# A first attention stage rebuilt around one narrow PSUM bank

## What was changed

The two wide slots take scores alone (and the first batch's context and x). The 512 columns of the second `pv` bank become one narrow bank, `bank`, for keys, values in four parts, some context, x, norms and output; the queries go through `pv` ahead of the weighted values. ScalarE writes the high part straight from PSUM and VectorE the low part, which frees the bank. Parts that have to lie on the other half of the partitions are moved there by SBUF-to-SBUF transfers, 12 per pair. The keys of odd pairs are computed in halves over two steps. Norms are turned once per pair; the null key's share is collected over a batch, turned once, and multiplied with the null value's output in the last product. GpSimd keeps the weight splits, cut in pieces.

```diff
+    FRONT = {"even": {1: "Q'"}, "odd": {1: "Q'"}, "turn": {1: "Q'"}, "final": {},
+             "last": {0: "C2", 1: "C4", 2: "C5", 3: "C7"}}
+    BACK = {"even": {0: ("K0'",), 1: ("V0",), 2: ("K1'",), 3: ("V1",), 5: ("V2",), 6: ("V3",)},
+            "odd": {0: ("K0a",), 1: ("K0'",), 2: ("K1a",), 3: ("K1'",)},
...
+    MIDDLE = {"turn": "C1", "last": "Z", "final": "Z"}
...
+        pv = es.enter_context(nc.psum_tensor("a_pv", [P, 2, HALF], F32))
+        bank = es.enter_context(nc.psum_tensor("a_bank", [P, 512], F32))
...
+            def pack_keys(pair, par, half, n):
+
+                cols = slice(half * 512, (half + 1) * 512)
+                sp.wait_ge(k_hi, pair * 2 + (half + 1))
+                for e in range(2):
+                    own = slice(e * DH, (e + 1) * DH)
+                    sp.dma_start(kst[par][e][own, cols].bitcast(F32), kh[own, cols].bitcast(F32)).then_inc(k_packed, 16)
+                sp.wait_ge(bank_free, n + 1)
+                for e in range(2):
+                    own, other = slice(e * DH, (e + 1) * DH), slice((1 - e) * DH, (2 - e) * DH)
+                    sp.dma_start(kst[par][e][other, cols].bitcast(F32), kl[own, cols].bitcast(F32)).then_inc(k_packed, 16)
...
+            def scores(where, pair, par, s, low=None):
 
                 t, e = s // 2, s % 2
                 if s == 0:
+                    pe.wait_ge(*low)
+                    pe.wait_ge(k_packed, pair * 128 + 128)
+                    pe.wait_ge(q_packed, pair * 64 + 64)
...
-            def spread_norms(at, h):
-
-                pe.wait_ge(r_done, at.half(h) * 3 + 3)
-                pe.wait_ge(tb_free[0], at.bank0_norm(h))
-                out = tb[0][:, :].rearrange("p (w q) -> p w q", w=2)
-                for w in range(2):
-                    for t in range(2):
-                        src = rmat[:, h, w, 2 * t:2 * t + 2, :].rearrange("p e d -> p (e d)")
-                        mm = nc.tensor.transpose(out[:, w, t * P:(t + 1) * P], src, ident[:, :])
...
+            def spread_norms(at):
+
+                pe.wait_ge(r_spread, at.pair() + 1)
+                out = narrow(at.narrow("R"))
+                for t in range(QT):
+                    mm = nc.tensor.transpose(out[:, t * P:(t + 1) * P], rmat[:, t, :, :].rearrange("p e d -> p (e d)"),
+                                             ident[:, :])
...
+                    mm = nc.tensor.matmul(out[:, i * D:(i + 1) * D], shareT[:, t * P:(t + 1) * P], null_out[:, :],
+                                          start=False, stop=True)
...
                 for s in range(STEPS):
                     if s < 6:
+                        scores(at.wide(s + 2), None, at.par, s + 2)
                     elif not at.last:
+                        scores(at.wide(s + 2), nxt, 1 - at.par, s - 6, (front_free, at.front(1) + 1))
+                    if s in FRONT[at.kind]:
+                        front(at, s)
                     transposes(at, s)
                     if s >= 4:
                         weighted_values(at, 0, s - 4)
...
+                    for name in BACK[at.kind].get(s, ()):
+                        filler(at, name)
                 for quarter in range(4):
                     weighted_values(at, 1, quarter)
+                    if quarter == 1 and at.kind in MIDDLE:
+                        filler(at, MIDDLE[at.kind])
+                spread_norms(at)
...
+            def keys_high(n, pair, half):
+                src = narrow(n)
+                if half == 0:
+                    act.wait_ge(k_packed, pair * 128)
+                nc.scalar.copy(kh[:, half * 512:(half + 1) * 512], src[:, 0:512]).then_inc(k_hi, 1)
...
+            def keys_low(pair, half):
+                dve.wait_ge(k_hi, pair * 2 + half + 1)
+                if half == 0:
+                    dve.wait_ge(k_packed, pair * 128)
+                own = slice(half * 512, (half + 1) * 512)
+                nc.vector.tensor_tensor(kl[:, own], bank[:, 0:512], kh[:, own].bitcast(F32), ALU.subtract
+                                        ).then_inc(bank_free, 1)
```

More of the change, by code:

```diff
@@ L84, in __init__ @@
             self.par = odd
-            self.names = ((LAST if self.more else FINAL) if self.last else ODD) if odd else EVEN
+            if last_quad:
+                self.kind = ("last" if self.more else "final") if odd else ("turn" if not final else "even")
+            else:
+                self.kind = "odd" if odd else "even"
         def even(self):
@@ L92, in next_quad, with narrow, front, narrow_before @@
             return (0 if self.last_quad else self.q + 1), self.b * QUADS + (self.q + 1)
[L94 to L102, removed]
+        def narrow(self, name):
+            n = len(HEAD) + (len(ORDER[self.even().kind]) if self.odd else 0) + ORDER[self.kind].index(name)
+            return self.b * PER_BATCH + self.q * PER_QUAD + n
+        def front(self, s):
+            return self.b * FRONTS + self.q * 2 + (self.odd + list(FRONT[self.kind]).index(s))
+        def narrow_before(self, name):
+            return self.b * PER_BATCH + (len(HEAD) - len(ORDER["last"]) + ORDER["last"].index(name))
+        def wide(self, s):
+            return (self.odd * STEPS + s) % 2, (self.b * (PAIRS * STEPS // 2) + self.q * STEPS
+                                                + ((self.odd * STEPS + s) // 2 + WIDE_BEFORE[(self.odd * STEPS + s) % 2]))
         def pair(self, plus=0):
@@ L110, in step, with head_wide @@
             return self.b * (PAIRS * STEPS) + self.q * (2 * STEPS) + (self.odd * STEPS + s)
[L112 to L129, removed]
+    def head_wide(n):
         return n % 2, n // 2
@@ L280, in _ @@
             load_kq(1, P)
+            for half in range(2):
+                pack_keys(0, 0, half, half)
+            pack_queries(0, 0, bank_free, HEAD.index("Q'"))
             def body(at):
@@ L297, in body @@
                     residual(at.b)
-                    if not at.final:
+                    if at.more:
                         for g in range(2, 4):
+                            sp.wait_ge(bank_full, (at.even().narrow("C1") if g == 2 else at.narrow("C3")) + 1)
                             load_context(at.b + 1, g)
+                if at.more:
+                    nxt = at.pair(1)
+                    pack_keys(nxt, 1 - at.par, 0, at.narrow("K0'"))
+                    if not at.last:
+                        pack_queries(nxt, 1 - at.par, front_free, at.front(1))
+                    pack_keys(nxt, 1 - at.par, 1, at.narrow("K1'"))
+                    if at.last:
+                        pack_queries(nxt, 1 - at.par, bank_free, at.narrow("Q'"))
             all_pairs(sp, body)
@@ L332, in split_weights_v @@
                 alone(pool)
[L333 to L352, removed]
+                split(wv_raw, wv, wv_split, quad * 2, [slice(c, c + 1) for c in range(CC)])
             def root(i, count):
@@ L381, in body @@
             def body(at):
[L382 to L386, removed]
                 if not (at.last_quad and at.final):
-                    split_weights_kq(at.pair(2))
                     if at.last_quad and not at.odd:
                         root(0, at.b + 1)
+                    pool.wait_ge(bank_full, at.narrow("K1'") + 1)
@@ L392, in body @@
+                    alone(pool)
+                    split_weights_k(at.pair(2))
+                    if at.last:
+                        pool.wait_ge(bank_full, at.narrow("Q'") + 1)
+                    else:
+                        pool.wait_ge(front_full, at.front(1) + 1)
+                    alone(pool)
+                    split_weights_q(at.pair(2))
+                if at.after_batch:
+                    root(1, at.b - 1)
+                if not (at.last_quad and at.final):
                     if not at.odd:
-                        i, n = at.slot("V1")
@@ L405, in _, with narrow @@
         def _(pe):
[L406 to L409, removed]
+            def narrow(n):
+                pe.wait_ge(bank_free, n)
+                return bank
             def three(out, a, b, start, stop):
@@ new lines, in context_tile, with front @@
+            def context_tile(b, j, out, full):
+                g, t = j // 2, j % 2
+                pe.wait_ge(ctx_loaded[g % 2], b * 32 + (g // 2 * 16 + 16))
+                for c in range(CC):
+                    mm = nc.tensor.transpose(out[:, c * P:(c + 1) * P], ctx_in[g % 2][:, t, c * P:(c + 1) * P], ident[:, :])
+                mm.then_inc(full, 1)
+            def front(at, s):
+                pe.wait_ge(norm_done, at.pair())
+                pe.wait_ge(front_free, at.front(s))
+                out, name = pv[:, :, :].rearrange("p h q -> p (h q)"), FRONT[at.kind][s]
+                if name[0] == "C":
+                    context_tile(at.b + 1, int(name[1]), out, front_full)
+                else:
+                    queries(out, front_full, at.pair(1))
@@ new lines, in x_tile, with keys @@
+            def x_tile(n, b, c):
+                pe.wait_ge(xn_done, b + 1)
```

(195 more changed lines are left out.)

475 lines of the change are left out of this document (205 added, 270 removed), and 2 rows, old and new, of the table BACK.

## The computation

```python
def _L0_xattn_ref(x, context, Wq, Wkv, null_kv, Wout, ln_scale, ln_bias):
    # x (8,512,256) after a layernorm, context (8,1024,512), 16 heads of 64
    q = _split_heads(jnp.einsum('bnd,df->bnf', x, Wq))
    k, v = jnp.split(jnp.einsum('bmc,cf->bmf', context, Wkv), 2, axis=-1)
    k, v = (_split_heads(k), _split_heads(v))
    k = jnp.concatenate((nk, k), axis=-2)      # nk, nv: null_kv, one more key and value
    v = jnp.concatenate((nv, v), axis=-2)
    attn = jax.nn.softmax(jnp.einsum('bhid,bhjd->bhij', q * scale, k), axis=-1)
    out = jnp.einsum('bhij,bhjd->bhid', attn, v)
    out = jnp.einsum('bnf,fd->bnd', out.transpose(0, 2, 1, 3).reshape(b, -1, INNER), Wout)
    ...                                        # layernorm of out, times ln_scale, plus ln_bias
```

## The kernel as it stood

| what | value |
|---|---|
| time of one launch, median | 3966.02 us |
| time of the profiled execution | 3957.04 us |
| its span | 3955.2 us |
| busy over the span: TensorE, VectorE, ScalarE, GpSimd | 3515.9, 2597.7, 1794.2, 1284.8 us |
| window 1000 to 1300 us, busy: TensorE, VectorE, ScalarE, GpSimd | 282.40, 194.05, 137.39, 90.87 us |
| granted TensorE clock, eight windows of 300 us, 100 to 2500 us | 0.96 to 0.99 of full speed |
| VectorE key subtraction, L742, 64x1024 | 128 of them, 1977 ns each |
| transfer of keys of 128 KB from SBUF to SBUF in a later stage | 2.4 us from issue to landing |

### Its profile

One profiled execution on the slowest core, in us unless ns is written; L12 is line 12 of the kernel. 1 busy time (PEld: TensorE's weight loads), 2 busy tenths in 40 slices (PEclk: granted clock), 3 DMA queues, 4 the chain that ended last, 5 costly groups with the idle time before them and its releaser, 6 DMA issues. The chain is left out here.

```text
span 3955.2 us, 63086 instructions
## 1 busy us (share of the span) xinstructions
PE 3515.9 (89%) x21874; PEld 2564.1 (65%) x21874; DVE 2597.7 (66%) x4956; ACT 1794.2 (45%) x2730; POOL 1284.8 (32%) x1079
## 2 busy tenths in 40 slices
PE   7999999999999999999999999999355599999688
PEld 6777777777777777777777777777233344444377
DVE  5666767576576757657665666766489687787344
ACT  3444445344444534434443444445145266666322
POOL 3322422332242233223223322321110355555532
PEclk8999999999999999999999999999699699999899
DMA  2000001000100100010110011000111554543111
GB/s 78 24 29 30 18 30 35 15 24 29 36 18 30 35 15 24 29 36 14 34 35 15 16 37 35 14 29 1 64 54 43 147 132 110 132 126 78 42 43 32
DMA packets 200165, 174.81 MB, mean 44 GB/s; under 512 B 21600, under 2 KB 177632, under 8 KB 199904
## 3 DMA queue, kind: packets, MB, share of 16 engines
q1 hardware_dynamic: 199328, 170.64, 15.1%
q10 hardware_dynamic: 576, 0.79, 0.1%
HBM read 116.86 MB, written 16.78 MB: 34 GB/s over the span
## 5 line engine op out<-in xcount | busy, mean ns | idle before, releaser
L716 DVE CUSTOM_DVE_ANT_0 a_scored<-a_slot,a_zero 128x1024 f32<-128x1024 f32 x512 | 626.6, 1224 | 664.8 <-PE a_slot L486 638.2
L637 ACT ACTIVATE a_probs<-a_scored,a_bias 128x1024 f32<-128x1024 f32 x512 | 591.2, 1155 | 489.4 <-DVE a_bias L720 488.8
L497 PE MATMUL a_tb<-a_ident,a_probs 128*128 128x128 f32 x4096 | 559.3, 279 | 89.6 <-DVE a_pt L726 77.3
L497 PEld LDWEIGHTS a_tb<-a_ident,a_probs 128*128 128x128 f32 x4096 | 487.8, 144 | 183.5 <-DVE a_pt L726 89.7
L340 POOL TENSOR_SCALAR a_kst<-a_k_raw 128x1024 fp32r<-128x1024 f32 x128 | 132.3, 1051 | 1237.6 <-ACT a_k_raw L619 1237.6
L513 PE MATMUL a_pv<-a_pt,a_v 128*64 128x256 f32 x4096 | 528.4, 396 | 2.7 <-issue 2.7
L1515 POOL TENSOR_TENSOR c_ps<-c_pT 128x512 f32<-128x512 f32 x256 | 322.0, 1288 | 259.7 <-ACT c_pT L1701 259.7
L643 ACT COPY a_pt<-a_tb 128x512 f32<-128x512 f32 x512 | 298.4, 583 | 217.0 <-PE a_tb L497 215.5
L1805 DVE CUSTOM_DVE_ANT_0 c_plain<-c_slot,c_penalty 128x1024 f32<-128x1024 f32 x256 | 306.7, 1221 | 109.5 <-PE c_slot L1567 107.6
L1701 ACT ACTIVATE c_pT<-c_slot,c_pen_key 128x1024 f32<-128x1024 f32 x256 | 284.8, 1114 | 206.6 <-PE c_slot L1612 203.4
L513 PEld LDWEIGHTS a_pv<-a_pt,a_v 128*64 128x64 f32 x4096 | 273.5, 139 | 161.7 <-issue 65.4
(11 more groups left out here) (233 smaller groups left out, 6765.7 us busy)
## 6 DMA issues: line engine op xcount, KB each, us to landing
a_ctx_in<-in_ctx SPq DMA_DIRECT2D x32, 512.0 KB, 4.4
a_wk_raw<-in_L_xattn_Wkv SPq DMA_DIRECT2D x64, 256.0 KB, 2.7
a_wv_raw<-in_L_xattn_Wkv SPq DMA_DIRECT2D x32, 512.0 KB, 4.0
c_kT<-c_kh SPq DMA_DIRECT2D x128, 128.0 KB, 2.4
a_wq_raw<-in_L_xattn_Wq SPq DMA_DIRECT2D x64, 128.0 KB, 2.4
c_k_in<-in_ctx SPq DMA_DIRECT2D x16, 512.0 KB, 4.2
c_kT<-c_kl SPq DMA_DIRECT2D x64, 128.0 KB, 2.4
c_v<-in_ctx SPq DMA_DIRECT2D x16, 512.0 KB, 3.8
```

The lines of the kernel that those rows point to most:

```text
L497: mm = nc.tensor.transpose(tb[k][:, j * P:(j + 1) * P], p[s % 2][:, m:m + P], ident[:, :])
L637: nc.scalar.activation(p[s % 2][:, :], scored[s % 2][:, :], ACT.Exp, bias=bias[:, s:s + 1], scale=SCALE, accum_out=dsum[:, s:s + 1]).then_ ...
L716: nc.vector.tensor_tensor_reduce(scored[s % 2][:, :], src[:, :], zero[:, 0:1].to_broadcast([P, M]), 1.0, LEAST, ALU.add, ALU.max, rowmax[: ...
```

## Timing with the edit

The kernel now needs 5.0% less time.

The rebuilt kernel takes 3766.06 us (3763.19 to 3767.56, 4 runs) beside 3965.84 us before: a ratio of 0.9496, 95% interval 0.9479 to 0.9512, so 200 us less. The profiled execution of after has a span of 3763.3 us.

What follows compares the result with a forecast made beforehand. TensorE was taken to bound the rebuilt stage. Savings of 95 us idle, 38 us clock and 40 us norm turns, minus 8 us null terms, gave 165 us, so 3800 us, between 3715 and 3900.

Steps and rivals of the forecast that it cites:

- What bounds the stage: In the rebuilt stage: TensorE bounds it, idle for only about 151 us between 100 and 2750 us.
- The step that named the cause: At the second transpose bank, 76.5 us of waits: VectorE's long key subtractions (1977 ns each) wait for GpSimd and go.
- Idle time: TensorE's waits between 100 and 2750 us: 95 of about 151 us saved.
- The clock: TensorE's granted clock over the stage, mean 0.975, falling after idle stretches: worth about 66 us, 38 taken as saved.
- Norms: TensorE's norm turns, 80.2 us for 492 transposes: half disappear, saving 40 us.
- Null terms: Null terms in the output: added work of perhaps 8 us.
- The feared narrow bank and late transfers: Turn of each pair: TensorE stalls some 3 us twice, clock falls, 640 us lost, about 4350 us; slower given 0.10.
- Stalls half as long: Milder case of the narrow-bank and late-transfer stalls of TensorE: about 4050 us.

## Afterwards

### Why the prediction was right, and which terms were not

The time was forecast at 3800 us in a range of 3715 to 3900, and is 3766: 200 us gained, 166 forecast.

**The main cause.** The largest single part of the gain comes from a hold between two engines. In the kernel before, GpSimd subtracted the queries' low part, two inputs in SBUF, in 2.37 us, and subtractions of two SBUF inputs and copies from SBUF by VectorE that met it stood still until it ended; 24 times, in odd pairs, TensorE then waited 2.6 to 3.3 us, mostly 2.96, for VectorE to empty a transpose bank. With that one GpSimd operation left out, and the weight splits held back until VectorE's key subtractions were done, the old kernel took 3872.92 us in place of 3966.2, 93 us less, nearly half of the 200. Holding the weight splits back and only moving that operation brought nothing (3961.68 us beside 3953.12). In the new kernel the wait for that bank is 4.2 us in sum, where it was 76.5. There the low parts are subtracted from PSUM, and that isn't held: with GpSimd's key-weight subtraction done four times over beside it, the subtraction kept 690 to 693 ns. The Trainium skill, page "SBUF — State Buffer", section "Who interferes with whom", states that VectorE and GpSimd share a pair of SBUF ports by an exclusive lock, that an instruction of VectorE with two SBUF inputs contends for it with GpSimd's reads, and one with at most one SBUF input outside the two-port modes does not. By that rule the trace agrees for the 3.20 us against 1.2 of the old subtraction and the 690 ns of the new one. By the same section a copy can run in a two-port mode and then contends too. A copy of 128x8 took 2.37 us in place of 0.16, as long as GpSimd's subtraction beside it.

**What bounds the stage: right.** TensorE does; in the new stage it is busy 296.31 of 300 us (1000 to 1300 us). Turning the norms of each pair twice made the kernel 27 us longer, and the added turns take TensorE 27.5 us.

**The step that named the cause: half right.** It said that VectorE's long key subtractions wait for GpSimd. The wait of TensorE did end with VectorE's key work; but the subtractions are long because they are held up in execution, 3.20 us for one of 1.2, and not by waiting for a result: ahead of all 128 together VectorE is idle for 4.0 us. The difference matters: when GpSimd's subtraction was only moved behind the key subtraction, that fell to 1220 ns, a small copy behind it was held instead, and the time did not fall (ratio 1.002). The step also left out what remains without the hold: a stall of 0.69 us, and of 1.54 us with the queries' subtraction on VectorE, so probably VectorE's own queue.

**Idle time: too small.** Of about 151 us of TensorE's waiting 95 were taken as saved; it was 117 (150.5 to 33.5 us), and 121 over the whole stage. Besides the transpose bank, the waits for slots that held raw results went, 16.2 and 9.4 us, now that scores have the slots alone (the 16.2 us are of the values' products, the 9.4 of the scores), and those for the copies of the norms, 10.9 and 4.7 us.

**The clock: right in kind, too small.** After the stall of 2.96 us the granted clock is at half, 1.2 of 2.4 GHz, and then back. Windows of the kernel before (length; busy of TensorE, its weight loads, VectorE, ScalarE, GpSimd; granted clock; share and GB/s of the transfers):

```profile
1304.00:1306.00 2.00, 2.00 (x10) 1.24 (x11) 1.97 (x2) 0.94 (x4) 0.00 (x0) 0.50 0.77 226
1306.00:1308.00 2.00, 2.00 (x7) 1.10 (x4) 1.27 (x6) 1.24 (x2) 0.00 (x0) 0.50 0.60 194
1310.00:1312.00 2.00, 2.00 (x14) 1.19 (x13) 1.67 (x7) 1.67 (x4) 0.00 (x0) 1.00 0.00 0
```

It did not fall after every stall: after 18 of the 24 the next eight weighted-value matmuls took 1.88 us or more, after 6 of them the usual 1.08. After all 24 stalls of 1.54 us, with the queries' subtraction on VectorE, they took 1.08, and so after all 24 that were left without the hold. Without the hold the stage ended 90 us earlier, at 2701.8 us: TensorE was idle for 51 us less, and the same 16768 matmuls kept it busy for 39 us less, which is what the clock gave there. With the queries' subtraction on VectorE, where the clock stayed up after the stalls too, it was 28 us. For the whole change 38 were forecast. Over the whole stage the same windows before and after, 100 to 2500 us, read

```profile
100.00:2500.00 2400.00, 2261.96 (x14533) 1783.50 (x14532) 1561.30 (x3044) 1093.58 (x1872) 724.41 (x570) 0.97 0.09 27
```

```profile
100.00:2500.00 2400.00, 2368.48 (x15585) 1894.05 (x15584) 1355.09 (x2861) 1170.08 (x2028) 382.05 (x553) 1.00 0.26 68
```

and the same transposes, weighted values, scores, keys and values take 55 us less of TensorE, by the busy time of their groups (the first three 68 less, the last two 13 more, in other blocks). Of the 74 us of busy time that the new stage saves, 8 are norms and null terms, as below; the other 66 are clock and closer blocks, which no run tells apart.

**Norms: right. Null terms: too small.** Halving the norm turns was put at 40 us. What a block of turns takes from TensorE is the time from its start to the start of the next block:

```profile
1314.23 0.66 PE L526 MATMUL a_tb<-a_ident,a_rmat 128*128 128x128 f32 x4
1314.82 3.67 PE L513 MATMUL a_pv<-a_pt,a_v 128*64 128x256 f32 x32
1318.42 0.66 PE L526 MATMUL a_tb<-a_ident,a_rmat 128*128 128x128 f32 x4
1318.84 0.48 PE L486 MATMUL a_slot<-a_kst,a_qs0h 128*128 128x512 f32 x1
```

```profile
1405.96 0.66 PE L594 MATMUL a_bank<-a_ident,a_rmat 128*128 128x128 f32 x4
1406.37 0.48 PE L555 MATMUL a_slot<-a_kst,a_qs0h 128*128 128x512 f32 x1
```

Before, a pair has a block of 0.59 us amid the weighted values and one of 0.42; after, one of 0.41. Summed over the stage, without idle time, it is 65.8 and 26.6 us: 39 us less. The null value in the output was put at 8 us; counted the same way its products and turns take 25 us (22.2 + 6.1 = 28 us busy), and the product of null value and output weights another 6.2 us once, near the start. Together norms and null terms give 8 us, where 32 was forecast.

**The feared narrow bank and late transfers: did not come.** The longest wait of TensorE for the narrow bank is 1.5 us; no wait for a packed key or query shows between 100 and 2600 us, with the transfers landing 2.3 us after issue. (Stalls half as long would by the prediction's own terms have left 4029 us, not 4050.)

**What stays open.** Past the 93 us that the run without the hold shows, the other 107 us of the gain are read from traces, not from runs of their own. From the old kernel without the hold to the new one the stage ends another 105 us earlier: 70 us less idle time (the slots, the turn of a batch, the rest of the transpose bank) and 36 us less busy time, 8 of them norms and null terms and the rest clock and closer blocks. How much of it the split from PSUM and how much the slots of their own give wasn't tried.

### What to carry to other kernels

When an operation of VectorE is far longer in some places than at its shortest, look at what GpSimd runs in that moment before you look at semaphores; a semaphore that moves GpSimd's work can just move the hold to another operation of VectorE on SBUF, as in the run where GpSimd's subtraction was put behind the key subtraction (3961.68 us beside 3953.12). Take long work on SBUF off GpSimd where VectorE is near the critical path, or let VectorE read one input from PSUM. And price a block of matmuls that goes from its start to the next block's start (0.41 to 0.59 us for four turns), and matmuls added to a block by the block with and without them (0.43 us for four), not by the busy time of a short block (0.66 us).

### What the runs showed that was not expected

- The size of VectorE's operation doesn't matter to the hold: a copy of 8 elements per partition took 2.37 us, as long as GpSimd's 128x1024 subtraction that began 0.03 us ahead of it. Nor does GpSimd need two inputs: VectorE's subtraction of 128x4 took 0.46 us in place of 0.15 and ended with GpSimd's operation of one input.
- Stalls of nearly equal length, 2.94 to 2.97 us in 20 of 24 cases, lowered TensorE's clock in 18 of the 24 and left it in 6; after all 24 stalls of 1.54 us and all 24 of mostly 0.69 us, in the two runs that shortened them, the matmuls ran at the higher clock.
- 1.23 us more work on VectorE in each pair made the old kernel 57 us faster (3904.71 us beside 3961.79), since it took 2.37 us off GpSimd.
